# Split float32r parts for the attention's products with the rows and with x.Wog

## What was changed

Each of the two float32 products of outs(j) becomes three float32r products on high and low parts. ScalarE writes the high parts of the rows, of the attention matrix and of x.Wog (rows_hi, attention_hi, xw_out), VectorE subtracts to get the low ones (rows_lo, attention_lo, xw_lo). The parts of the rows lie where xg lay, in space that ffn1's first loads also use, so those loads now wait for the last update of h, and no longer for the last product of queries and keys.

```diff
         for j in range(T):
             if j >= 1 and j + 1 < T:
                 low_part(j + 1)
             if j + 1 < T:
                 masked(j + 1)
+            if 1 <= j and j + 1 < T:
+                xw_lo(j + 1)
+            if j + 1 < T:
+                attention_lo(j + 1)
             if j:
                 gated(j - 1)
+            if 1 <= j and j + 1 < T:
+                rows_lo(j + 1)
             for what, x in after[j]:
                 what(x)
```

The new functions of VectorE, and where it does them ahead of the loop:

```diff
+        def rows_lo(j):
+            n = ORDER[j]
+            r = rows_of(n)
+            v.wait_ge(xnh, j + 1)
+            v.tensor_tensor(xnp[0:r, j % 2, 1], xn[0:r, n, :], xnp[0:r, j % 2, 0], ALU.subtract).then_inc(lor, 1)
+
+        def xw_lo(j):
+            r = rows_of(ORDER[j])
+            v.wait_ge(xwr, j + 1)
+            v.tensor_tensor(xwp2[0:r, j % 2, 1], ps[0:r, XW_BANK, :], xwp2[0:r, j % 2, 0], ALU.subtract).then_inc(xwl, 1)
+
+        def attention_lo(j):
+            r = rows_of(ORDER[j])
+            v.wait_ge(ath, j + 1)
+            v.tensor_tensor(atp[0:r, j % 2, 1, 0:r], ats[0:r, j % 2, 0:r], atp[0:r, j % 2, 0, 0:r], ALU.subtract).then_inc(lor, 1)
...
         cls_xw()
+        xw_lo(0)
         v.wait_ge(qkr, 1)
...
         masked(0)
         cls_attention()
+        attention_lo(0)
+        xw_lo(1)
+        rows_lo(0)
+        rows_lo(1)
```

ScalarE:

```diff
-            s.activation(xw[0:r, j % 2], ps[0:r, XW_BANK, :], ACT.Copy).then_inc(xwr, 1)
+            s.activation(xwp2[0:r, j % 2, 0], ps[0:r, XW_BANK, :], ACT.Copy).then_inc(xwr, 1)
+
+        def rows_hi(j):
+            n = ORDER[j]
+            r = rows_of(n)
+            if j >= 2:
+                s.wait_ge(gor, j - 1)
+            s.activation(xnp[0:r, j % 2, 0], xn[0:r, n, :], ACT.Copy).then_inc(xnh, 1)
+
+        def attention_hi(j):
+            r = rows_of(ORDER[j])
+            s.wait_ge(atr, j + 1)
+            s.activation(atp[0:r, j % 2, 0, 0:r], ats[0:r, j % 2, 0:r], ACT.Copy).then_inc(ath, 1)
...
         for j in range(T):
             if j >= 1 and j + 1 < T:
                 high_part(j + 1)
+            if j + 1 < T:
+                attention_hi(j + 1)
             if 1 <= j and j + 1 < T:
                 xw_out(j + 1)
             square(j)
+            if 1 <= j and j + 1 < T:
+                rows_hi(j + 1)
             gate(j)
```

TensorE, and the loads of ffn1:

```diff
             if j:
-                t.wait_ge(xwr, j)
+                t.wait_ge(xwl, j)
...
-            mm = t.matmul(ps[0:r, O_BANKS[u], :], ats[0:r, u, 0:r], xn[0:r, n, :], start=True, stop=last)
+            t.wait_ge(lor, 2 * j + 2)
+            for i, (x, y) in enumerate(PARTS):
+                mm = t.matmul(ps[0:r, O_BANKS[u], :], atp[0:r, u, x, 0:r], xnp[0:r, u, y], start=(i == 0), stop=(last and i == 2))
             if not last:
                 mm = t.matmul(ps[:, O_BANKS[u], :], atcF[0:ROWS3, n, :], xc3[0:ROWS3], start=False, stop=True)
             mm.then_inc(ob, 1)
-            t.wait_ge(xwr, j + 1)
-            mm = t.matmul(ps[0:r, G_BANKS[u], :], ats[0:r, u, 0:r], xw[0:r, u], start=False, stop=last)
+            t.wait_ge(xwl, j + 1)
+            for i, (x, y) in enumerate(PARTS):
+                mm = t.matmul(ps[0:r, G_BANKS[u], :], atp[0:r, u, x, 0:r], xwp2[0:r, u, y], start=False, stop=(last and i == 2))
...
-    return sync, vector, gpsimd, scalar, tensor, qk
+    return sync, vector, gpsimd, scalar, tensor, hr
...
-        ffn1 = ffn_layer(nc, sem, sb, ps, d, dram, g, "ffn1", 352, 11, lambda sp: sp.wait_ge(gla[5], 5), xn_ready[1], gla_rest)
+        ffn1 = ffn_layer(nc, sem, sb, ps, d, dram, g, "ffn1", 352, 11, lambda sp: sp.wait_ge(gla[5], T), xn_ready[1], gla_rest)
```

More of the change, by code:

```diff
@@ L1437, in gla_layer @@
     kcz, own, ss, xg16 = a.take(NBL, ROWS3), a.take(NB), a.take(T), a.take(KD, NB)
-    assert a.at <= g.high_at
+    assert a.at <= g.high_at - 4 * P
     a = Arena(g.high, g.high_at, g.high_at)
@@ L1441, in gla_layer @@
     sg, pb, xw, ats, junk, gw = a.take(2, D), a.take(2, D), a.take(2, D), a.take(2, P), a.take(D), a.take(D)
+    f = Arena(g.gla_row_parts, 0)
+    xnp, xwp2 = f.take(2, 2, D), f.take(2, 2, D)
+    atp = Arena(g.gla_att_parts, 0).take(2, 2, P)
     F = (lambda x: x.rearrange("p b s -> p (b s)"))
+    xnh, xwl, ath, lor = sem("gla_rows_hi"), sem("gla_xw_lo"), sem("gla_attention_hi"), sem("gla_rows_and_attention_lo")
     w_in, wsp = sem("gla_weights_loaded"), sem("gla_weights_split")
@@ L1717, in scalar @@
         xw_out(1)
+        rows_hi(0)
+        rows_hi(1)
         s.wait_ge(acp, 1)
         s.activation(accF[0:ROWS3], ps[0:ROWS3, ACC_BANK, :], ACT.Copy).then_inc(atcr, 1)
+        attention_hi(0)
         for j in range(T):
@@ L1884, in look_through @@
         self.high = over("moe_scratch", self.high_at, WORDS)
+        self.gla_row_parts = over("gla_row_parts", self.high_at, self.high_at + 8 * D, F32R)
+        self.gla_att_parts = over("gla_att_parts", self.high_at - 4 * P, self.high_at, F32R)
 def tower(nc, d, out):
```

## The program it belongs to

```python
def _L1_attn_ref(hidden_states, Wq, Wk, Wog, Wig, g_weight):
    x = hidden_states
    q = x @ Wq.T
    k_sig = jax.nn.sigmoid(x @ Wk.T)
    q = jax.nn.silu(q) * SCALE
    gf = jax.nn.log_sigmoid(-k_sig)
    o = _gla(q, k_sig, x, gf)       # S = exp(g) S + k x^T; o = q S
    go = o @ Wog.T + x @ Wig.T
    rms = o * jax.lax.rsqrt(jnp.mean(o * o, axis=-1, keepdims=True) + EPS) * g_weight
    return rms * go * jax.nn.sigmoid(go)
```

## Where the time went without the edit

| what | value |
|---|---|
| median of 3 runs | 1689.75 us (1685.55 to 1690.22) |
| the profiled execution, its own time | 1689.88 us |
| its span in the profile | 1688.1 us |
| TensorE matmuls busy | 1466.6 us (87%) |
| VectorE busy | 807.5 us (48%) |
| ScalarE busy | 311.2 us (18%) |
| GpSimd busy | 384.2 us (23%) |
| 820 to 860 us: TensorE, VectorE, ScalarE busy | 40.00, 23.27, 9.48 us of 40 |
| 900 to 917 us: TensorE, VectorE, ScalarE busy | 12.17, 15.54, 6.58 us of 17 |
| granted TensorE clock in these two stretches | 1.00 and 0.81 |

### One profiled run, no edit

The page is one execution under the profiler, slowest core; times in us unless marked ns, Lnnn a source line. Parts: engine busy times, 40 slices in busy tenths (PEclk is TensorE's granted clock), DMA queues, the critical chain, the costliest instruction groups (busy, mean ns, idle before and its releaser), DMA issues.

```text
span 1688.1 us, 19110 instructions
## 1 busy us (share of the span) xinstructions
PE 1466.6 (87%) x6021; PEld 1006.8 (60%) x6022; DVE 807.5 (48%) x1718; ACT 311.2 (18%) x575; POOL 384.2 (23%) x302
## 2 busy tenths in 40 slices
PE   0293758999899999389998999999999899999994
PEld 0292325788544444247775788888888655665562
DVE  7895387655322222654668654555545422222221
ACT  1021213121111111232223211121111111111110
POOL 0380420620144443001211260000000033333321
PEclk9999788999999999599998999999999999999997
DMA  2276004210854544600000610000100584333335
GB/s 52 62 117 130 0 0 152 95 33 26 320 107 90 89 86 75 183 20 0 1 0 31 223 34 19 19 19 19 37 19 0 187 291 75 62 64 67 65 59 125
DMA packets 73761, 128.86 MB, mean 76 GB/s; under 512 B 28784, under 2 KB 32752, under 8 KB 71280
## 3 DMA queue, kind: packets, MB, share of 16 engines
q1 hardware_dynamic: 53616, 86.20, 16.4%
q0 software_dynamic: 20096, 42.02, 13.8%
HBM read 81.86 MB, written 47.50 MB: 77 GB/s over the span
## 4 chain that ended last, share of the span: by engine, by line
PE 82%; DVE 10%; DMA 2%; issue 2%; ACT 1%; SPq 1%; POOL 0%; POOLq 0%; DVEq 0%; ACTq 0%
PE ps L1325 20%; PE ps L1262 12%; PE ps L1375 11%; PE ps L1392 10%; PE ps L1371 8%; PE ps L1763 6%; PE ps L402 3%; PE ps L1360 2%; DVE held L455 2%; PE ps L511 2%; PE ps L1383 1%; PE ps L730 1%; DMA h_rows<-moe_scratch 1%; PE ps L1735 1%; PE ps L731 1%
## 5 line engine op out<-in xcount | busy, mean ns | idle before, releaser
L1325 PE MATMUL ps<-moe_rounded 128*128 128x512 f32 (+2 forms) x1800 | 383.2, 359 | 0.0
L1325 PEld LDWEIGHTS ps<-moe_rounded 128*128 128x128 f32 x1800 | 310.4, 188 | 54.8
L1102 DVE SCALAR_TENSOR_TENSOR held<-ps,moe_scratch,held 128x512 f32<-128x512 f32 (+1 forms) x255 | 183.5, 746 | 206.1 <-PE ps L1262 206.0
L1262 PE MATMUL ps<-moe_rounded 128*128 128x512 f32 (+3 forms) x885 | 236.3, 392 | 8.5 <-DVE held L1102 3.2
L1177 POOL DMA_INDIRECT moe_scratch<-xn_rows,moe_scratch x80 | 78.4, 980 | 563.8 <-PE ps L1360 550.8
L1375 PE MATMUL ps<-moe_experts,moe_scratch 128*128 x640 | 196.1, 459 | 1.4 <-ACT moe_scratch L1243 0.9
L1392 PE MATMUL ps<-moe_experts,moe_scratch 128*128 (+1 forms) x400 | 185.3, 593 | 2.7 <-DVE moe_scratch L1125 2.3
L1262 PEld LDWEIGHTS ps<-moe_rounded 128*128 128x128 f32 (+2 forms) x885 | 145.9, 170 | 62.5 <-DVE held L1102 10.5
L1186 POOL DMA_INDIRECT h_rows<-moe_scratch x80 | 126.6, 1583 | 236.1 <-DVE moe_scratch L1118 148.6
L1112 DVE TENSOR_TENSOR moe_scratch<-moe_scratch,ps 128x256 f32<-128x256 f32 (+1 forms) x80 | 37.7, 471 | 277.4 <-ACT moe_scratch L1249 277.4
L1375 PEld LDWEIGHTS ps<-moe_experts,moe_scratch 128*128 128x128 f32 x640 | 118.4, 190 | 61.1 <-issue 1.8
(11 more groups left out here) (273 smaller groups left out, 1436.2 us busy)
## 6 DMA issues: line engine op xcount, KB each, us to landing
moe_experts<-in_ffn_gate_up SPq DMA_DIRECT2D x8, 1408.0 KB, 15.6
xn_rows<-moe_xn SPq DMA_DIRECT2D x2, 4096.0 KB, 12.8
moe_experts<-in_ffn_gate_up SPq DMA_DIRECT2D x8, 1024.0 KB, 12.0
moe_experts<-in_ffn_down SPq DMA_DIRECT2D x16, 512.0 KB, 14.4
h_rows<-held SPq DMA_DIRECT2D x8, 1024.0 KB, 4.2
moe_scratch<-in_ffn_sh_gate_up SPq DMA_DIRECT2D x15, 512.0 KB, 3.3
out<-h_rows SPq DMA_DIRECT2D x4, 1032.0 KB, 10.0
tokens<-sb SPq DMA_DIRECT2D x64, 64.0 KB, 2.3
```

Of the source, the lines that this page charges most:

```text
L1102: v.scalar_tensor_tensor(out=hb[0:rows, t, :], in0=ps[0:rows, 4 + r % 3, :], scalar=sg[0:rows, t:t + 1], in1=hb[0:rows, t, :], op0=ALU.mul ...
L1262: mm = t.matmul(out, lhs(k, x), rhs(k, y), start=(k == 0 and i == 0), stop=(k == ks - 1 and i == 2))
L1325: mm = t.matmul(unit_banks(unit)[j], weights(k, x, j), xT[y][:, k, unit_cols(unit)], start=(k == 0 and i == 0), stop=(k == KD - 1 and i == 2))
```

## A guess before measuring

The prediction took TensorE to set the pace of the attention's loop, 9.34 us an iteration, with stalls from VectorE's new order: 1690 - 5 (products) + 34 (stalls) + 7 (end) + 1 (start) = 1727 us, between 1710 and 1744.

## Measured

The edit cost 3.3% of the run time.

The changed kernel takes 1743.35 us (median of 8 runs, 1742.39 to 1744.59), the kernel before 1688.16 us beside it (8 runs, 1685.55 to 1690.22): 55.2 us more, a ratio of 1.033 (95% interval 1.032 to 1.034).

What follows compares the result with a forecast made beforehand.

Steps and rivals of the forecast that it cites:

- Three float32r products in place of a float32 one save 0.32 us in a tile: TensorE, attention loop: float32 product about 0.86 us, three float32r 0.70 us; 16 full tiles save 5 us in all.
- a ring: Attention loop: VectorE's 3.1 us, D, then low_part, twelve products and ScalarE's copy (4.3 us) against a 9.0 us iteration.
- D - 1.6 us: TensorE's predicted stall per iteration with late VectorE work of length D; nine iterations from 4 to 14 lose 34 us.
- The roots and first updates: VectorE's late work in the attention loop, D of 6.4 us: share of the 34 us of stalls put at 14 us.
- the updates and solving: VectorE's late work of about 6 us, more in the first group, which solves twice: 16 us of the 34 us.
- the four normalized tiles: VectorE's late work next_xn, 2.88 us, in the attention loop: 4 us of the 34 us of stalls.
- At the end the last groups start 7 us later: End of the attention loop: VectorE, which already keeps TensorE waiting there, starts the last groups 7 us later.
- The start of the loop gets 1 or 2 us more: Start of the attention loop: 1 or 2 us more, entered in the sum as 1 us.
- A clock that falls in the stalls would add some: TensorE's clock in the stalls: a fall would add some time; no size given, nothing in the sum.
- The later loads of ffn1 stay hidden: Loads of ffn1, issued later after the change: should stay hidden, with no cost in the sum.

## Review

### Why the prediction was right in its mechanism and short in its size

The prediction had 1727 us in a range of 1710 to 1744; measured were 1743.35 us, inside by less than 1 us. The direction and the main cause were right, the sum was 37 us where 55.2 were measured; that the time still fell inside is owed to the width of the range.

The main cause of the measured outcome is the place in VectorE's fixed order of xw_lo(j+1), the subtraction that makes the low part of x.Wog. It waits for ScalarE's copy of x.Wog, which is made late in TensorE's iteration, and holds back the roots, updates and norms that used to run under TensorE's products. With only VectorE's order changed, so that those come first, and all the new work kept, the kernel took 1698.34 us, 46.5 us nearer to the kernel before. With only a wait at that place added to the kernel before, and no new work, it took 1720.09 us, 30.7 us more. With the new operations of VectorE cut to 8 columns the changed kernel still lost 36.9 us. So the place alone makes 31 to 37 of the 55 us. The other 18 to 25 us come with the amount of new work, but only at that place, where it lengthens every stall: in the other order the whole change, new work and all, stands at 8.65 us.

- *Three float32r products in place of a float32 one save 0.32 us in a tile, 5 us in all.* Right: an iteration without a stall went from 9.34 to 8.96 us, 0.38 us. The Trainium skill, page "FP8 and Floating Point Precision", section "TensorE Precision Notes", has true float32 as four passes through the array; the trace before agrees nearly, with about 0.86 us for a float32 product and 0.23 us for a float32r one, a ratio of 3.7.
- *VectorE has room for the new parts, but their order makes a ring, and TensorE stalls for D - 1.6 us where VectorE has late work of D.* Right, and somewhat high. Nine stalls came, each in TensorE's iteration behind the one in which VectorE has the late work, 34 us by the prediction: 30.7 us of idle time, or about 33 us by the lengths of the iterations. The roots and first updates were to cost 14 us and cost 12.6 us of idle time, the updates and solving 16 and 16.5 us, the four normalized tiles 4 and 1.6 us. For a D of 6.4 us the rule gives 4.8 us; the first stall, behind 6.24 us of late work, had 4.18 us.
- *At the end the last groups start 7 us later.* Right: TensorE's longest wait for VectorE at ffn1's start grew from 3.05 to 9.16 us, and the stretch by 6.1 us.
- *The start of the loop gets 1 or 2 us more.* Mis-sized: it got 5.4 us more, of which TensorE waits 2.07 us for xw_lo(0), which stands behind a reciprocal of 3.37 us on VectorE, and 4.20 us for rows_lo(0), which stood behind the class tokens' operation of 2.29 us. The operations were priced, not what they queue behind. With rows_lo(0) and the small steps before it made ahead of the class tokens' operation that stretch took 2.8 us less by the trace, though the kernel's 1741.49 us isn't clear of noise.
- *A clock that falls in the stalls would add some.* This is the step that failed: it was named and put at nothing in the sum. Behind each of the six long stalls twelve products took 4.4 to 5.5 us and not 3.0, at a granted clock of 0.50 (1.2 GHz) where it was read. Filling just those stalls with products nobody uses brought the clock back to 1.00 and the kernel to 1731.78 us, 12.8 us less than the change, against 13.4 us counted in the trace. The Trainium skill, page "TensorE: Matmul & The Clock Gate", part 1, says that "the default state is throttled, and activity releases the throttle"; this trace agrees, with 0.50 behind 4.22 us of idle time and 1.00 behind 0.53 us.
- *The later loads of ffn1 stay hidden.* Right by the trace: they were issued at 973.55 us, and ScalarE's first operation on them ran at 987.26 us, right behind its last one on the turned tiles and 55.5 us later than before, as the whole stretch.

The sum again with measured sizes, each by the traces: saved -5; stalls +33; slow products +13; the end of the loop and ffn1's start +7; the loop's start +5; before it +1: 54 of 55.2 us.

### What to carry to other kernels

When each engine follows a fixed order, ask of every new wait what stands behind it in that queue, not only whether the engine has room: with VectorE half idle (48% busy) the change cost 55 us here, and the same work in another order 9. Put work that depends on the current iteration's last product behind the work that depends on nothing new. And price a stall of TensorE with the products behind it: 30.7 us of idle time here brought 13.4 us of half-speed products.

### What the runs showed of the hardware

TensorE's clock fell in rather short gaps, and not in each. In the kernel before with only the wait added, gaps of 2.39, 2.42, 2.22 and 2.18 us were followed by twelve products of 4.4 to 4.6 us, at a mean granted clock of 0.59 to 0.65, and one more gap of 2.42 us by twelve of 2.99 us, at 1.00. At the start of the loop, where the changed kernel and the one with VectorE's other order run the same instructions, a gap of 2.07 us was followed by 24 products of 5.72 us at 1.00 in the one and of 7.32 us at 0.76 in the other. So a gap of 2.1 to 2.4 us went either way; what decides it wasn't tried, and part of a difference at the loop's start can be this. Gaps of 0.4 to 0.8 us ahead of the second twelve, from the first stall on, lowered it in none of the runs.

Extra products can pay: with 122 of them in the six long stalls the changed kernel was 12.8 us faster than without. They have to stand where the engine is idle: with 112 of them, 48 of which came in iterations without a stall, it was 7.6 us slower.
